# x lo and the Newton iterations on GpSimd, the seed of the inverse norms ahead of the query rotation

### What does this kernel compute?

```python
x = L0_attn_x                                   # (8, 512, 128) f32
x = layernorm(x + causal_attention(x, Qw, Kw, Vw))
x = layernorm(x + local_transformer(x, ...))

# local_transformer: DEPTH 6, 16 heads of 64, window 32
for i in range(DEPTH):
    x = attn_layer(shift_tokens(x), Wqkv[i], q_scale[i], k_scale[i], Wo[i]) + x
    x = ffn_layer(shift_tokens(x), ...) + x

def attn_layer(x, Wqkv, qs, ksc, Wo):
    q, k, v = heads(x @ Wqkv)
    q, k = l2norm(q) * qs, l2norm(k) * ksc      # l2norm: t / max(|t|, 1e-12) over the 64 of a head
    q, k = rotary(q), rotary(k)                 # with tables that grow and fall by position
    return local_attention(q, k, v) @ Wo        # a window and the one before it, softmax(8 * q.k)
```

### What does the change do?

GpSimd makes `x_lo` of tile t + 1 in step t, between its additions of chunks 1 and 2; VectorE's `stage` goes. VectorE's `inverse_norms` keeps the clamp, the seed and the factor (3 operations) and stands between the last sum of squares and the rotation of chunks 2 and 3. GpSimd's `refine` runs the iterations in 12 operations in place of VectorE's 9, each waiting for the one before, after its four additions.

```diff
+            def split_x(slot, t, l, pos):
+                at = slice(slot * P, (slot + 1) * P)
+                pool.wait_ge(xt_ready, t + l + 1)
+                pool.tensor_tensor(x_lo[:, at], xs_all[:, bass.ds(pos, P)], x_hi[:, at].bitcast(F32), ALU.subtract)\
+                    .then_inc(x_split, 1)
+
+            def refine(j, t):
+                y, h, a = rn[:, j % 2, :, :], nt[:, 0, :, :], nt[:, 1, :, :]
+                pool.wait_ge(seeded, (t + 1) * SEED)
+                done = [0]
+                def step(ins):
+                    ins.then_inc(newton, 1)
+                    done[0] += 1
+                    pool.wait_ge(newton, t * NEWTON + done[0])
+                for _ in range(NEWTON_STEPS):
+                    step(pool.tensor_tensor(a, y, h, ALU.mult))
+                    step(pool.tensor_tensor(a, a, y, ALU.mult))
+                    step(pool.tensor_tensor(a, a, three_halves[:, :].rearrange("p (c h) -> p c h", h=8), ALU.add))
+                    step(pool.tensor_tensor(y, a, y, ALU.mult))
+
             def attention_step(part, j, t0, l, b, h):      # GpSimd
...
                         pool.tensor_tensor(r, r, tmp[:, c % 2, :], ALU.add).then_inc(rope_done, 1)
-                    pool.wait_ge(newton, (t + 1) * NEWTON)
+                        if c == 1:
+                            split_x(1 - j % 2, t + 1, l, next_tile(part, j, b, h))
+                    refine(j, t)
                     for c in range(QC):
                         r = heads8(rt[:, j % 2, c, :])
                         pool.wait_ge(rope_done, t * QC + c + 1)
...
                 if has[0]:                                  # TensorE
-                    pe.wait_ge(x_split, t + 1)
+                    pe.wait_ge(x_split, t + l + 1)
                     project(j, t, part, (0, 1))
...
-            def stage(j, t, l, b, h):                       # VectorE
-                at = slice(j % 2 * P, (j % 2 + 1) * P)
-                dve.wait_ge(xt_ready, t + l + 1)
-                dve.tensor_tensor(x_lo[:, at], xs_all[:, bass.ds(b * SKEW + h * (2 * P) + j * P, P)], x_hi[:, at].bitcast(F32),
-                                  ALU.subtract).then_inc(x_split, 1)
...
             def inverse_norms(j, t):
...
                 step(dve.tensor_scalar(s, s, 1e-24, None, ALU.max))
                 step(dve.tensor_scalar(y.bitcast(I32), s.bitcast(I32), -0.5, float(0x5F3759DF), ALU.mult, ALU.add))
                 step(dve.tensor_scalar(h, s, -0.5, None, ALU.mult))
-                for _ in range(NEWTON_STEPS):
-                    step(dve.tensor_tensor(a, y, h, ALU.mult))
-                    step(dve.tensor_tensor(a, a, y, ALU.mult))
-                    step(dve.scalar_tensor_tensor(out=y, in0=a, scalar=1.5, in1=y, op0=ALU.add, op1=ALU.mult))
...
-                if has[0]:
-                    stage(j, t, l, b, h)
                 if has[2]:
                     maxima(at[2], t - 2)
...
                 elif has[0]:
                     sum_squares(j, t, part, range(QC))
+                    inverse_norms(j, t)
                     rotate(j, t, part, (2, 3), h)
                 if has[3]:
                     normalise(at[3], t - 3, part == "first")
-                if has[0]:
-                    inverse_norms(j, t)
...
-NEWTON = 3 + 3 * NEWTON_STEPS
+SEED = 3
+NEWTON = 4 * NEWTON_STEPS
```

More of the change, by code:

```diff
@@ L91, in build @@
         nt = sb("nt", [P, 2, QC, 8])
+        three_halves = sb("three_halves", [P, QC * 8])
         kT = sb("kT", [P, PAIRS, 2 * P])
@@ L182, in build @@
         rope_done = sem("rope_done")
+        seeded = sem("seeded")
         newton = sem("newton")
@@ L397, in _ @@
             pool.memset(xs_all[:, :], 0.0).then_inc(const_done, 1)
+            pool.memset(three_halves[:, :], 1.5).then_inc(const_done, 1)
             pool.memset(kT[:, :, :], 0.0).then_inc(const_done, 1)
@@ L466, in meet @@
             def meet(l, n):
+                split_x(0, l * TPL + TPL, l + 1, 0)
                 tables(l + 1)
@@ L472, in _ @@
                 split(0, c)
+            split_x(0, 0, 0, 0)
             layers(pool, attention_step, ffn_step, meet, split)
@@ L752, in meet @@
                 pe.wait_ge(lo_split, l * UC + 2 * UC)
-                pe.wait_ge(x_split, l * TPL + TPL + 1)
+                pe.wait_ge(x_split, l * (TPL + 1) + TPL + 2)
                 project(0, l * TPL + TPL, "first", (0, 1))
@@ L1044, in inverse_norms @@
             def inverse_norms(j, t):
-                s, y, h, a = ss[:, :, :], rn[:, j % 2, :, :], nt[:, 0, :, :], nt[:, 1, :, :]
+                s, y, h = ss[:, :, :], rn[:, j % 2, :, :], nt[:, 0, :, :]
                 dve.wait_ge(ss_ready, t * QC + QC)
@@ L1050, in step @@
                 def step(ins):
-                    ins.then_inc(newton, 1)
+                    ins.then_inc(seeded, 1)
                     done[0] += 1
-                    if done[0] < NEWTON:
-                        dve.wait_ge(newton, t * NEWTON + done[0])
+                    if done[0] < SEED:
+                        dve.wait_ge(seeded, t * SEED + done[0])
                 step(dve.tensor_scalar(s, s, 1e-24, None, ALU.max))
@@ L1152, in meet @@
                 t = l * TPL + TPL
-                stage(0, t, l + 1, 0, 0)
                 dve.wait_ge(tab_ready, l * 4 + 8)
@@ L1200 @@
 IN_LOADS = 16 * 7
-CONSTS = 10
+CONSTS = 11
 LOW, HIGH = range(PAIRS // 2), range(PAIRS // 2, PAIRS)
 NEWTON_STEPS = 3
-NEWTON = 3 + 3 * NEWTON_STEPS
+SEED = 3
+NEWTON = 4 * NEWTON_STEPS
 def rope_tables():
```

### Where does the old version spend its time?

The page is one execution under the profiler, slowest core; times in us unless marked ns, Lnnn a source line. Parts: engine busy times, 40 slices in busy tenths (PEclk is TensorE's granted clock), DMA queues, the critical chain, the costliest instruction groups (busy, mean ns, idle before and its releaser), DMA issues. The chain is left out here.

```text
span 3782.5 us, 168005 instructions
## 1 busy us (share of the span) xinstructions
PE 3308.6 (87%) x64464; PEld 2545.8 (67%) x64464; DVE 2982.3 (79%) x6906; ACT 2631.0 (70%) x9425; POOL 2097.7 (55%) x1958
## 2 busy tenths in 40 slices
PE   7599998889999979999888999997999998999986
PEld 4477777567777657777657777765777765777774
DVE  4688887688888578888668888758888857888866
ACT  4477777377777557777647777746777755888863
POOL 1455555665555555555465555555555556555643
PEclk9799999999999999999999999999999999999998
DMA  1011111011111111111102111201111111111110
GB/s 62 18 51 50 50 50 51 31 52 50 50 50 50 42 38 52 50 50 50 59 16 53 50 50 50 56 25 50 50 50 50 50 50 32 51 50 53 53 37 22
DMA packets 109797, 175.28 MB, mean 46 GB/s; under 512 B 26160, under 2 KB 32432, under 8 KB 108848
## 3 DMA queue, kind: packets, MB, share of 16 engines
q1 hardware_dynamic: 109616, 172.88, 16.8%
HBM read 19.69 MB, written 2.10 MB: 6 GB/s over the span
## 5 line engine op out<-in xcount | busy, mean ns | idle before, releaser
L421 POOL TENSOR_TENSOR rt<-rt,tmp 128x512 f32<-128x512 f32 x768 | 971.7, 1286 | 736.4 <-DVE tmp L1033 736.0
L426 POOL TENSOR_TENSOR rt<-rt,rn 128x512 f32<-128x512 f32 x768 | 786.4, 1053 | 526.4 <-DVE rn L1062 526.4
L839 ACT ACTIVATE pr<-bank,mx 128x64 f32<-128x64 f32 x3072 | 913.7, 335 | 9.9 <-DVE mx L1068 9.8
L581 PE MATMUL bank<-w_hi,x_lo 128*128 128x512 f32 x1152 | 536.4, 466 | 321.1 <-DVE tmp L1033 208.4
L830 ACT ACTIVATE sq<-bank 128x512 f32<-128x512 f32 x768 | 451.7, 600 | 375.6 <-PE bank L583 303.6
L839 ACT ACTIVATION_READ_ACCUMULATOR pr<-bank,mx 128x1 f32 x3072 | 704.2, 230 | 0.0
L1032 DVE TENSOR_TENSOR rt<-bank,tab 128x512 f32<-128x512 f32 x768 | 526.8, 686 | 200.3 <-ACT sq L830 189.5
L581 PEld LDWEIGHTS bank<-w_hi,x_lo 128*128 128x128 f32 x1152 | 219.5, 191 | 499.1 <-DVE tmp L1033 332.9
L1033 DVE TENSOR_TENSOR tmp<-bank,tab 128x512 f32<-128x512 f32 x768 | 522.4, 680 | 0.0
L1042 DVE TENSOR_REDUCE ss<-sq 128x8 f32<-128x512 f32 x768 | 490.8, 680 | 33.4 <-ACT sq L830 15.4
L583 PE MATMUL bank<-w_hi,x_hi 128*128 128x512 f32 x1152 | 461.3, 400 | 0.0
(11 more groups left out here) (129 smaller groups left out, 6365.2 us busy)
## 6 DMA issues: line engine op xcount, KB each, us to landing
vw<-v SPq DMA_DIRECT2D x768, 64.0 KB
vw<-v SPq DMA_DIRECT2D x384, 128.0 KB
vwx<-v SPq DMA_DIRECT2D x384, 128.0 KB
w_in<-wqkv SPq DMA_DIRECT2D x6, 1536.0 KB, 6.1
wo_s<-wo SPq DMA_DIRECT2D x6, 512.0 KB, 7.3
out<-x SPq DMA_DIRECT2D x8, 256.0 KB, 2.3
w_s<-w SPq DMA_DIRECT2D x6, 341.0 KB, 3.0
w_s<-w SPq DMA_DIRECT2D x6, 192.0 KB, 2.8
```

Source lines behind the costliest of these rows:

```text
L421: pool.tensor_tensor(r, r, tmp[:, c % 2, :], ALU.add).then_inc(rope_done, 1)
L426: pool.tensor_tensor(r, r, per_head(rn[:, j % 2, c, :]), ALU.mult).then_inc(norm_done, 1)
L581: nc.tensor.matmul(bank_[:, :], lo, w_h, start=True, stop=False)
L839: e = act.activation(pr[:, j % 2, c, par, :], ps[par][:, c * SLOTS:(c + 1) * SLOTS], ACT.Exp, bias=mx[:, j % 2, par, c:c + 1], accum_out=r ...
```

### How long did it take before?

| | before |
|---|---|
| median of 3 runs | 3788.52 us (3787.88 to 3791.19) |
| the profiled execution | 3784.48 us, span 3782.5 us |
| busy: PE / VectorE (DVE) / ScalarE (ACT) / GpSimd (POOL) | 3308.6 / 2982.3 / 2631.0 / 2097.7 us |
| granted TensorE clock, mean | 0.981 |
| 1000 to 1100 us (loop): PE / DVE / ACT / POOL busy | 90.45 / 86.53 / 78.50 / 59.04 us |
| all waits of TensorE's `x_lo` matmuls (L581) | 321.1 us, of which 208.4 for DVE `tmp` L1033 |

### What happened to the run time?

The kernel now needs 12.4% more time.

The changed kernel takes 4259.36 us (median of 4 runs, 4253.79 to 4268.32) against 3788.2 us, a ratio of 1.1244 with a 95% interval of 1.1223 to 1.1265: 471 us slower. The forecast was slower, 4090 us between 3940 and 4210; the time lies above that range.

What follows compares the result with a forecast made beforehand. A new loop ring through GpSimd was to set the pace, 17.4 us a tile for 15.7: 286 us in 168 tiles and some 15 outside, 3788.5 + 301, about 4090 us, between 3940 and 4210; slower 93%.

Steps and rivals of the forecast that it cites:

- A new ring through GpSimd: Loop tiles: GpSimd waits for x_hi before adding chunks 2 and 3; period 17.4 us in place of 15.7.
- its first part: Value projection to key turn: x_hi at 1014.19, x_lo 0.4 us, additions 2.53, Newton 4.1, half of 2.09; turn at 1022.4.
- From the key turn to the next second value projection: Loop, through ScalarE, query projections and squares: 7.05 us as before, plus 0.65 us of seed; next value projection at 1030.1.
- The sum: 1.7 us more a tile, 286 us in 168 tiles, plus some 15 us in the first steps of six layers.
- The wait for `x_lo` would go: Old loop ring loses TensorE's wait for x_lo, 0.51 us in one step and about half that in the other.
- another ring: The new one through GpSimd, 17.4 us; with small operations at most 0.2 us, the old rules, about 3775 us.

### Why was the prediction right in its direction and its mechanism, and too low?

The main cause of the loss: GpSimd's queue is in order, and the change put `x_lo`, whose input ScalarE makes only behind the value projections, in front of two additions whose input was there (931.5 us of waiting, where the wait for the additions' own input had been 736.0 before), and twelve Newton operations, one every 0.33 us, behind them. The additions start 2.15 us behind the second value projection, where they had started 1.17 us ahead of it. Together they push the normalised keys past the time when TensorE wants to turn them; it then waits for them for 286.9 us, and a loop tile takes 18.39 us in place of 15.72. Moving `x_lo` two additions back, with everything else as changed, took 4259 us down to 3965. Putting only the iterations back on VectorE gave 3959 us, putting only `x_lo` back there 3974 us. So neither is the cause alone: either fits in the slack that the chain had, and both do not. The slack was about 3.5 us a tile: before the change the first normalised keys were ready 5.1 us behind the second value projection (1012.71 to 1016.77, and 1.05 for the multiplication), and TensorE turned them 8.6 us behind it (at 1021.35). What these three kernels still lose, 175 to 190 us, comes from the seed ahead of the query rotation and from TensorE's clock, which falls behind the longer wait: with the seed put behind the rotation too nothing of the loss is left, and with the wait filled in its place 102 us of it are gone.

The steps of the prediction, one by one:

- A new ring through GpSimd would set the pace. Right, and nearly every term of its first part: `x_lo` 0.41 us (0.4 foreseen), two additions 2.51 (2.53), twelve Newton operations 3.99 (4.1, from 0.34 each; measured 0.33). From the value projection to the start of `x_lo` it is 1.78 us where 1.48 was foreseen, since GpSimd starts 0.27 us behind the end of `x_hi`. From the second value projection to the key turn the terms as given add up to 9.6 us, the prediction took 9.7, and it measures 9.78 in the loop tile from 1004.18 to 1022.50 us and 9.92 on the mean of the loop.
- From the key turn to the next second value projection, 7.05 us and 0.65 for the seed, together 7.7. This is the step that failed: the term measures 8.54 us in that tile (1013.96 to 1022.50), 8.44 in the one before it (995.74 to 1004.18) and 8.46 on the mean. The tile before, whose clock was 1.00 throughout, shows what is in it. The key turns now wait halfway for GpSimd's next multiplication, so the query projections start 1.33 us behind the first turn (995.74 to 997.07) where it was 0.79 (1005.66 to 1006.45): 0.54 us more. The last sum of squares ends 3.00 us behind that (at 1000.07) where it was 3.69 (at 1010.14): 0.69 less, since VectorE has rotated the keys by then and only waits for ScalarE's squares (1.27 us of it in that tile). From there to the query rotation it is 1.57 us where it was 0.03: 1.54 more, not 0.65, because the clamp takes 1.01 us and not 0.2. It starts during an addition on GpSimd and ends with it, in 147 of 168 tiles. In the tile from 1004.18 us the clamp took 0.18; there the turns cost 0.54 and the seed 0.71 more, and the query projections ran at the lower clock, which with the sums behind them makes the other 0.24. The prediction had neither the wait inside the turns nor the hold of the clamp.
- The other assumption left out: that TensorE's speed stays what it was. The granted clock fell from a mean of 0.981 to 0.947. How much of the 471 us this is was not measured in the changed kernel itself. In the kernel with `x_lo` two additions back it was: filling 1.0 us of TensorE's 1.62 us wait with idle work kept the clock at 1.00 in the tile looked at, and took 102 us off (3965 to 3863).
- The sum: 1.7 us a tile foreseen, 2.67 measured; 15 us outside the loop foreseen, about 35 measured (484 less 449, between the profiled executions).
- The wait for `x_lo` would go: right (102.4 to 14.1 us). It buys nothing while another ring is longer. With `x_lo` behind all four additions and the seed behind the rotation as well, nothing else changed, the kernel takes 3779.5 us, 0.3% less than before the change; of the 471 us nothing is then left. Even there the loop gains nothing, 15.81 us a tile against 15.72: TensorE now waits 48.8 us for the attention output, which VectorE makes later because the seed, at its new place, is held as well (1.76 us for its three operations in place of 0.60). In that order of undoing, 294 us belong to the place of `x_lo` and 186 to the place of the seed with the clock that falls behind it. In the other order the seed gives 223 us and `x_lo` 257, so the shares are not fixed numbers.
- My expectations for the kernels with one half undone or `x_lo` moved by two additions, 3830 to 3900 us, missed by 65 to 84 us, and for one reason. The clamp took 0.18 us in all three, and the seed cost the 0.7 us a tile that I had counted. What I had not counted is what the longer wait does to the matmuls behind it; with `x_lo` moved and the wait filled, a loop tile takes 16.07 us, where 16.1 had been expected of the move alone.

The hold of VectorE agrees with what the Trainium skill says in "SBUF — State Buffer", section "SBUF: two separate sides": GpSimd and those operations of VectorE that run in a two-port mode or have two SBUF inputs (these against a GpSimd operation that reads SBUF) take a shared pair of ports in turn, for a whole instruction. The trace bears it out, with 0.18 against 1.01 us for the clamp and, with the iterations on VectorE, 0.19 against 1.20 us for one of them.

### What carries over to other kernels?

Work on an in-order engine is not moved by its length alone: ask when its input is made, and what stands behind it in the queue. Two moves that are each hidden can share one slack, so add them along the chain before pricing them one at a time. An operation put on the ring costs its own time, what another engine's port use adds to it, and, if it makes TensorE wait longer, the speed of the matmuls that follow.

### What did the runs show of the hardware that was not expected?

- A VectorE operation on 32 elements per partition that reads and writes SBUF, 0.18 us when GpSimd is idle, takes up to 1.2 us when it starts during a GpSimd addition of 1.27 us, and the record shows it as busy and not as idle time. Its end falls on that of GpSimd's operation. VectorE's multiplications with one input from PSUM and its sums of squares kept their 0.68 us beside the same additions.
- VectorE was held before the change too. VectorE's `x_lo`, which TensorE then waited for (102.4 us in total), took 0.60 us in the median tile and up to 1.18, beside GpSimd's multiplications. With the iterations on GpSimd and `x_lo` back on VectorE the median is 0.29 us.
- With `x_lo` two additions back, a wait of 1.62 us before the value projections was followed by half the clock (0.52 from 1008 to 1011 us). One of 0.84 us at the same place in the kernel before the change, and one of 0.60 us with the gap filled, were not. The wait alone does not settle it: in the changed kernel the clock stayed at 1.00 from 1003 to 1009 us, behind a wait of 1.67 us (1002.98). The way from the second value projection to the next key projection is 4.84 us at the full clock and 6.23 us when about its first 3 us run at 0.52.
- A GpSimd multiplication of 128x32 takes 0.25 us and dependent ones follow every 0.33 us; VectorE's followed every 0.22 us.
